# Moving the destination projection of a graph layer behind the last chunk of selected edges

**Profiler page.** How to read it: one execution, slowest core, us unless ns; L and a number is a source line. 1 busy time by engine, 2 the same in 40 slices (tenths; PEclk the granted TensorE clock), 3 DMA queues, 4 the chain that set the end, 5 groups by cost and what they waited for, 6 DMA issues and landing times.

```text
span 1074.5 us, 22115 instructions
## 1 busy us (share of the span) xinstructions
PE 956.0 (89%) x5152; PEld 479.4 (45%) x5250; DVE 840.1 (78%) x3075; ACT 518.4 (48%) x1814; POOL 797.2 (74%) x839
## 2 busy tenths in 40 slices
PE   7596999999999999999999999999999999600587
PEld 6343444444444444444444444444444444300355
DVE  7585888879878888797987978878887688664675
ACT  5456544654466345653366434664356524715022
POOL 6676777777777777777777777777777777777674
PEclk9798999999999999999999999999999999855699
DMA  7622444444434443444344543444434443423233
GB/s 287 197 57 71 133 131 111 121 130 140 111 121 139 131 125 114 131 140 131 119 125 126 149 130 102 138 131 139 124 111 136 121 133 108 130 86 110 64 107 99
DMA packets 79502, 134.57 MB, mean 125 GB/s; under 512 B 18491, under 2 KB 32443, under 8 KB 79396
## 3 DMA queue, kind: packets, MB, share of 16 engines
q0 software_dynamic: 24992, 51.23, 19.4%
q1 hardware_dynamic: 34246, 63.56, 16.5%
q10 hardware_dynamic: 20158, 18.80, 6.2%
HBM read 69.31 MB, written 61.00 MB: 121 GB/s over the span
## 4 chain that ended last, share of the span: by engine, by line
PE 72%; POOL 9%; DVE 7%; issue 6%; DMA 3%; ACT 1%; DVEq 1%; POOLq 0%; SPq 0%
PE ps L980 66%; POOL gath L397 5%; POOL gath L416 3%; PE ps L1001 2%; PE ps L969 2%; DVE runm L734 1%; DVE gath L726 1%; DVE hot L699 1%; PE ps L991 1%; DMA gath<-m_tab,last_i 1%; PE ps L961 1%; DMA gath<-q_tab,src_idx 1%; DVE arena L565 1%; POOL gath L381 1%; DVE xs L795 1%
## 5 line engine op out<-in xcount | busy, mean ns | idle before, releaser
L397 POOL DMA_INDIRECT gath<-q_tab,src_idx x732 | 726.7, 993 | 238.5 <-issue 202.7
L980 PE MATMUL ps<-hot,arena 128*128 128x512 bf16 x3577 | 808.7, 381 | 9.9 <-DVE hot L699 4.6
L980 PEld LDWEIGHTS ps<-hot,arena 128*128 128x128 bf16 x3675 | 355.0, 98 | 440.1 <-issue 19.4
L699 DVE TENSOR_SCALAR hot<-code 128x512 bf16<-128x512 bf16 x1225 | 299.1, 301 | 71.2 <-PE ps L980 66.0
L497 ACT ACTIVATE a_sign<-a_row,minus_a 128x128 bf16<-128x128 f32 x832 | 322.1, 387 | 55.9 <-issue 44.0
L726 DVE SCALAR_TENSOR_TENSOR gath<-ww_b,w_sb,gath 128x128 f32<-128x128 f32 x732 | 237.2, 343 | 89.4 <-DMA gath<-q_tab,src_idx 55.7
L734 DVE SCALAR_TENSOR_TENSOR runm<-runm,keep,gath 128x128 f32<-128x128 f32 x731 | 251.9, 345 | 23.0 <-issue 2.4
L499 ACT ACTIVATE b_sign<-b_row,dst_sb 128x50 bf16<-128x50 f32 x832 | 267.4, 321 | 0.0
L508 ACT COPY turned_rows<-ps 128x512 f32<-128x512 f32 x25 | 14.7, 586 | 326.5 <-PE ps L991 311.8
L416 POOL DMA_INDIRECT gath<-m_tab,last_i x49 | 47.0, 959 | 19.6 <-issue 12.5
L969 PE MATMUL ps<-b_sign,a_sign 128*128 128x50 bf16 x832 | 38.4, 186 | 21.0 <-ACT b_sign L499 21.0
(11 more groups left out here) (114 smaller groups left out, 360.5 us busy)
## 6 DMA issues: line engine op xcount, KB each, us to landing
m_tab<-runm SPq DMA_DIRECT2D x183, 256.0 KB, 2.3
gath<-q_tab,src_idx POOLq DMA_INDIRECT x732, 2.8
m_tab<-turned_rows ACTq DMA_DIRECT2D x25, 256.0 KB, 2.7
src_rows<-in_src_dram ACTq DMA_DIRECT2D x23, 256.0 KB
keep_rows<-keep_tab ACTq DMA_DIRECT2D x23, 256.0 KB
xs<-in_x_dram SPq DMA_DIRECT2D x7, 448.0 KB, 7.8
hT<-runm SPq DMA_DIRECT2D x7, 448.0 KB, 3.9
q_tab<-pm SPq DMA_DIRECT2D x7, 448.0 KB, 3.9
```

Source lines behind the costliest of these rows:

```text
L397: pool.indirect_dma_start(gath[:, s, j, :], None, q_tab, bass.IndirectOffsetOnAxis(src_idx[:, k:k + 1], 0)).then_inc(last_gathered[j] if n ...
L699: nc.vector.tensor_scalar(hot[:, place, :], code[:, :], float(t), None, ALU.is_equal).then_inc(hot_made, 1)
L980: last = nc.tensor.matmul(ps_pick[half], pieces[:, t, k, :], hot[:, place, :], start=False, stop=t == NT - 1 and k == 2)
```

**Old kernel.**

- time, median of 3: 1076.13 us
- profiled execution: time / span: 1077.16 us / 1074.5 us
- PE busy (matmul): 956.0 us, 89%
- DVE busy (VectorE): 840.1 us, 78%
- POOL busy (GpSimd): 797.2 us, 74%
- ACT busy (ScalarE): 518.4 us, 48%
- chain that ended last: PE 72%, POOL 9%, DVE 7%, issue 6%
- granted TensorE clock, mean: 0.949

**Computes.**

```python
def layer(z, edge_weight, edge_src, edge_dst, Wm, bm, W1, b1, W2, b2):
    Wd, Ws, ww = Wm[:H], Wm[H:2 * H], Wm[2 * H]
    msgs = z[edge_dst] @ Wd + z[edge_src] @ Ws + edge_weight[:, None] * ww[None, :] + bm
    agg = segment_max(msgs, edge_dst, num_segments=n)
    agg = where(deg[:, None] > 0, agg, 0)
    hidden = relu(z @ W1a + agg @ W1b + b1)
    return hidden @ W2 + b2
h = maximum(layernorm(x), 0)
x = x + layer(h, edge_weight, src, dst, Wm, bm, W1, b1, W2, b2)
```

**Patch.** The seven groups of the destination projection are taken out of chunks 1 to 7 on TensorE and stand together behind chunk 24. ScalarE makes their seven copies behind its signs of chunk 24, and VectorE adds one group after each slot of the edge pass of chunk 24.

```diff
@@ -527,8 +527,9 @@
                         load_chunk(act, c + 1, (c + 1) % 2)
                 signs(BLOCKS * c + 2, 0)
                 signs(BLOCKS * c + 3, 1)
-                if c < NTG:
-                    turn_h(c)
+                if c == CHUNKS - 1:
+                    for g in range(NTG):
+                        turn_h(g)
 
 
             act.wait_ge(has_made, 1)
@@ -775,7 +776,7 @@
                                         bm_b[:, :].rearrange("p (t f) -> p t f", t=1).broadcast_to([P, TG, D]),
                                         ALU.add).then_inc(p_taken, 1)
 
-            def edge_pass(i, half, arrivals, made=True, first=False, turn_p=None, scan=True):
+            def edge_pass(i, half, arrivals, made=True, first=False, turn_p=False, scan=True):
 
                 for s in range(SLOTS):
                     edge_slot(i, s, first)
@@ -785,8 +786,8 @@
                         hot_tiles(i + 1, 1 - half, range(s * SLOTS, (s + 1) * SLOTS))
                     if s == 1 and scan:
                         scan_chunk(i, half, not (isinstance(i, int) and i < 2), first)
-                    if s == 2 and turn_p is not None:
-                        take_p(turn_p)
+                    if turn_p:
+                        take_p(s)
                     if s == 3 and first:
                         carry_keys()
 
@@ -802,14 +803,11 @@
             dve.wait_ge(dve_normed, TG - POOL_LAST)
             dve.wait_ge(weights_in, 16 * WEIGHTS)
             edge_pass(0, 0, 1, first=True)
-            edge_pass(1, 1, 2, turn_p=0)
-            with dve.Fori(1, 4) as k:
-                edge_pass(2 * k, 0, k + 1, turn_p=2 * k - 1)
-                edge_pass(2 * k + 1, 1, k + 2, turn_p=2 * k)
-            with dve.Fori(4, CHUNKS // 2) as k:
+            edge_pass(1, 1, 2)
+            with dve.Fori(1, CHUNKS // 2) as k:
                 edge_pass(2 * k, 0, k + 1)
                 edge_pass(2 * k + 1, 1, k + 2)
-            edge_pass(CHUNKS - 1, 0, 0, made=False)
+            edge_pass(CHUNKS - 1, 0, 0, made=False, turn_p=True)
             for g in range(NTG):
                 add_b2(g)
             for s in range(SLOTS // 2):
@@ -993,7 +991,7 @@
 
             QUARTER = -(-NT // BLOCKS)
 
-            def chunk(c, half, arrivals, first=False, p=None):
+            def chunk(c, half, arrivals, first=False):
                 if not (isinstance(c, int) and c < 2):
 
                     pe.wait_ge(scanned, c - 1)
@@ -1008,20 +1006,17 @@
                 if first:
                     for k in range(BLOCKS):
                         sum_signs(k, k % 2, k == 0)
-                if p is not None:
-                    p_group(p, isinstance(p, int) and p == 0)
 
             pe.wait_ge(ww_in, 16)
             chunk(0, 0, 1, first=True)
             pe.wait_ge(weights_in, 16 * WEIGHTS)
-            chunk(1, 1, 1, p=0)
-            with pe.Fori(1, 4) as i:
-                chunk(2 * i, 0, i + 1, p=2 * i - 1)
-                chunk(2 * i + 1, 1, i + 1, p=2 * i)
-            with pe.Fori(4, CHUNKS // 2) as i:
+            chunk(1, 1, 1)
+            with pe.Fori(1, CHUNKS // 2) as i:
                 chunk(2 * i, 0, i + 1)
                 chunk(2 * i + 1, 1, i + 1)
             chunk(CHUNKS - 1, 0, CHUNKS // 2 + 1)
+            for g in range(NTG):
+                p_group(g, g == 0)
             sum_signs(NH - 4, 0)
             sum_signs(NH - 3, 1)
             turn_chunk(CHUNKS - 1, 0)
```

**Outcome.** The kernel needs nearly the same time, 0.34% less.

The changed kernel took 1074.0 us (median of 7 runs, 1072.01 to 1075.67) against 1077.09 us for the kernel before in the same series (7 runs, 1075.47 to 1079.63): a ratio of 0.9966, 95% interval 0.9953 to 0.9980. It is faster by about 0.3%. The profiled execution took 1072.29 us and its span is 1070.4 us.

What follows compares the result with a forecast made beforehand. The prediction took GpSimd's gathers as the bound: TensorE's 27 us back could gain at most about 2 us of stall, counted as 1, with the end chain hidden, giving 1075 us, range 1071 to 1085.

Steps and rivals of the forecast that it cites:

- The gathers on GpSimd set the pace.: Where the change acts: 665 of 732 gathers were preceded only by 0.3 us of issue, so GpSimd, not TensorE, limits.
- About 2 us of GpSimd's waiting is left for the run of chunks, which caps the gain; I count 1.: Run of chunks: about 7.7 us of real stall, 5.5 most likely at the start; gain at most about 2 us.
- One projection takes 3.85 us on TensorE, 27 us in all.: Chunks 1 to 7: 14 matmul records of 275 ns per projection, 3.85 us; TensorE gets 27 us back.
- The seven groups become a chain at the end that the gathers hide.: Tail: groups near 4.9 us, last addition near 965, count about 980.5; VectorE catches up at about 987.6, gathers end as before.
- The strongest way to the other side, half the clock between groups.: End chain: at half clock a group takes near 9 us, count after 1005, kernel about 1096 us; slower overall 0.24.
- The likeliest class, the same time: Whole kernel: chance 0.46 of the same time, against faster 0.30 and slower 0.24.

**Why the prediction was right, and where it was wrong.**

The main cause of the measured gain: GpSimd's 732 gathers, each of 128 rows of the projected table, run one behind the other and set the time, and in the changed kernel fewer of them were stretched by VectorE. A gather that began while VectorE wrote one-hot tiles (the 128x512 matrices with which TensorE selects rows) was stretched from 0.945 to about 1.03 us in 144 of 193 cases; one that began while VectorE was idle, in none of 106. From 126 us on the stretched gathers went from 259 to 228, and the train of gathers from there to the last start from 869.62 to 865.96 us, 3.7 of the 4.1 us between the two traced spans. With the one-hot writes cut to two columns the train fell to 857.68 us and the kernel took 1062.4 us, where the kernel before took 1077.4 us in the same series: the length of these writes does reach the time. Why the change left fewer gathers stretched is not shown. The gain is small and did not repeat in size: 3.1 us between the medians in the first series, 1.7 us in the second (ratio 0.9987, interval 0.9973 to 1.0000).

The page "SBUF — State Buffer" of the Trainium skill, section "Who interferes with whom", says that VectorE and GpSimd share one pair of ports, held for a whole instruction, that `tensor_scalar` can take it, and that a VectorE instruction with at most one SBUF input outside the two-port modes does not contend. The trace agrees on the last two points: 144 of 193 gathers were stretched under the one-hot `tensor_scalar`, 0 of 24 under the scan that takes one input from SBUF and the other from PSUM. No run here shows by itself that the ports are held for a whole instruction.

- *The gathers on GpSimd set the pace.* This held. With 23.5 us of matmuls, whose result is overwritten, added to the changed kernel inside the chunks 1 to 13, GpSimd did not wait behind 126 us and the kernel took 1075.9 us, no more than the 1077.4 us of the kernel before in that series. TensorE's 89% and its 72% of the chain of waits did not make it the bound.
- *About 2 us of GpSimd's waiting is left for the run of chunks, which caps the gain; I count 1.* This step failed. Both real waits, 5.2 and 2.3 us beyond the usual 0.3, lie at 102.6 and 109.9 us, ahead of the first projection at 127.6 us, and they stayed. This term was worth nothing. The prediction treated the gathers' own pace as fixed and summed only the waits between them; it left out that a gather's length depends on what VectorE does when it begins. That omitted term was 3.7 of the 4.1 us between the traced spans. Nor did the gain arise where the projections had stood: up to the start of the 225th gather, at 341.9 us, the train took 215.4 us before and 215.5 us after.
- *One projection takes 3.85 us on TensorE, 27 us in all.* Mis-sized by two. Records of 275 ns overlap: 14 of them took 1.80 us, and TensorE was busy with all seven groups for 12.7 us before. Multiplying a record's duration by its count overstates such a group. Nothing hung on it, since TensorE was not the bound.
- *The seven groups become a chain at the end that the gathers hide.* This held, with room to spare because of the shorter groups: the last addition ended at 956.2 us instead of near 965, the count came at 972.1 instead of 980.5, and VectorE again waited for the gathers (3.37 us at 990.7). With the destination projection left out altogether the kernel took 1074.8 us, beside 1074.0 and 1075.1 us for two series of the changed kernel.
- *The strongest way to the other side, half the clock between groups.* It happened in one group: that at 935.85 us took 3.25 us instead of 1.80, and the granted clock was 0.66 between 935 and 940 us. It was hidden like the rest.

The time of 1075 us and its range held the measurement of 1074.0, and that nothing waits for the chain at the end was foreseen for the right reason. That the time came so near was luck in part: the gain was 3.1 us where 1 was forecast, and it came by a way that the sum did not contain. The likeliest class, the same time, holds only in so far as 0.3% is next to nothing; the gain is clear of the noise in the first series and at its edge in the second.

What stays open: why more gathers were stretched with the seven groups in chunks 1 to 7. Seven groups of matmuls put back there on TensorE alone, with copies and additions left at the end, brought the time back to 1077.2 us (1076.8 for the kernel before in that series) and the stretched gathers to 262, so matmuls alone can undo the gain. But such groups in the chunks 1 to 13 gave 1075.9 us and 242, and the whole projection moved to the chunks 17 to 23 gave 1075.7 us and 252. The count follows neither TensorE's work nor how far VectorE is behind the gathers, and in the first trace the gain comes behind 341.9 us, when nearly all of the moved work was over. It was counted in one trace for each kernel, and two traces of the changed kernel gave 228 and 236.

**What to carry to other kernels.**

Where one engine issues back to back, find its waits in time before counting them as recoverable, and then ask whether the length of its own instructions is constant: sort them by what the neighbouring engine was doing when they began. A share of the chain of waits is not a bound when a ring of buffers lets two engines run at nearly the same pace; adding work to the suspect engine tells it cheaply. Here work moved on an engine that was not the bound shifted the time by 0.1 to 0.3%, by the lengths of another engine's instructions; a gain of that kind should not be expected to add up or to repeat in size.

**What the runs showed of the hardware.**

- An indirect gather of 128 rows occupied GpSimd 0.945 us, with 0.305 us to the next one. From 126 to 950 us no trace has a stretched one that began while VectorE was idle or scanning out of PSUM. Under additions of 128x896 f32 with both inputs in SBUF (seven in 7.09 us) a gather took 1.70 us.
- Messages and maxima of 128x128 f32, with two inputs in SBUF, stretched gathers too: 35 of 137 and 43 of 176 in the changed kernel, and 121 of 319 where the one-hot writes were cut.
- TensorE ran one group of 14 f32 records in 3.25 us, having idled 2.64 us ahead of it, and the next in 1.80 us. The granted clock was 0.66 of full speed between 935 and 940 us, which takes in the slow group, and 1.00 between 940 and 955 us; between 955 and 975 us, where TensorE was busy 3.79 of 20 us, it was 0.52. Full speed is 2.4 GHz and the lower level 1.2 GHz.
